# Four value products side by side, 64-row logits, gate shares applied early and tile lists read by pairs in a four-layer model on one core

### Which function is being tuned?

```python
x = x + _L0_attn_a_ref(_layernorm(x, axis=-1), ...)
x = x + _L0_ffn_ref(_layernorm(x, axis=-1), ...)
x = x + _L0_attn_b_ref(_layernorm(x, axis=-1), ...)
x = x + _L0_ffn_ref(_layernorm(x, axis=-1), ...)
...
# _L0_attn_b_ref, after the rotation of q and k
logits = jnp.einsum('btkgh,bskh->bkgts', q, k)
probs = jax.nn.softmax(logits.astype(jnp.float32), axis=-1).astype(logits.dtype)
enc = jnp.einsum('bkgts,bskh->btkgh', probs, v)
...
# _L0_ffn_ref, of one expert; combine is a token's share of each expert
gu = x @ w_gu.T
g, u = jnp.split(gu, 2, axis=-1)
h = jax.nn.silu(g) * u
return (acc + h @ w_d.T * ce[:, None], None)
```

### What does the change do?

- In the softmax attention a head pair's keys lie once in 64 rows and once more in the other 64, the logits of two heads use one half each, and the four value products of two units follow each other directly. The number of buffers for probabilities is 4, and the key transposes are halved.
- In the expert stages the share is multiplied into gate times up (two operations of VectorE a pair in place of one), and ScalarE copies the result out of PSUM; the copy of the result slots moves from behind the down product to ahead of the gating.
- The tile lists are laid out by pairs, and one register load takes two entries. The tiles of an expert are counted by an add and a shift instead of a comparison with 16 bounds.
- Seven early result scatters are issued one a slot from slot 6 on, in place of 4 (first stage) or 6 (second) in slot 12. The last sums wait for 44, 58, 65 or 72 pairs, by tile, in place of 44, 58 or 72.

```diff
-COVERED = 2 * TT * RANKS + E
+COVERED = [int(n * TT * RANKS) + (E if n < B else 0) for n in (2, 3, 3.5, B)]
...
+COVERED[-1] = TILES
...
-    def tiles_of(self, steps, dst, count, least):
+    def tiles_of(self, steps, dst, count, more):
 
         nc = self.nc
-        steps(nc.vector.tensor_tensor(self.full[:, :, :], count[:, :, None].broadcast_to([P, E, NT]),
-                                      least[:, None, :].broadcast_to([P, E, NT]), ALU.is_ge))
+        steps(nc.vector.tensor_scalar(self.counts[:, 0, :], count, float(more), None, ALU.add))
         steps.settle()
-        steps(nc.vector.tensor_reduce(dst, self.full[:, :, :], AX.X, ALU.add))
+        steps(nc.vector.tensor_scalar(self.counts[:, 1, :], self.counts[:, 0, :], P.bit_length() - 1, None,
+                                      ALU.arith_shift_right))
+        steps.settle()
+        steps(nc.vector.tensor_copy(dst, self.counts[:, 1, :]))
         steps.settle()
 
     def count_tiles(self, dve, f):
...
+            steps(nc.vector.tensor_tensor(both(self.le), twice(self.upto), iota, ALU.is_le))
+            steps(nc.vector.tensor_tensor(both(self.own), twice(self.since), iota, ALU.is_le))
             steps(nc.vector.tensor_tensor(flat(self.ahead), flat(self.begin), flat(self.since), ALU.subtract))
             steps.settle()
-            steps(nc.vector.tensor_tensor(flat(self.own), flat(self.own), flat(self.le), ALU.subtract))
...
+            steps(nc.vector.tensor_tensor(both(self.le), both(self.own),
+                                          tables.expert[:, None, 0:Q * E].broadcast_to([P, 2, Q * E]), ALU.mult))
+            steps(nc.vector.tensor_reduce(self.valid[:, :], both(self.own), AX.X, ALU.add))
+            steps.settle()
+            steps(nc.vector.tensor_reduce(self.eid[:, :], both(self.le), AX.X, ALU.add))
+            steps(nc.vector.tensor_tensor(both(self.own), both(self.own), twice(self.ahead), ALU.mult))
+            steps.settle()
...
-    LOADED = (COVERED // 2, COVERED // 2, (COVERED + TT * RANKS) // 2, PAIRS)
+    LOADED = [COVERED[sum(t >= n for n in (2 * TT, 3 * TT, 3 * TT + TT // 2))] // 2 for t in range(NT)]
...
+            return nc.values_load_multi_w_load_instructions(
+                routing.tab[at:at + 1, n, first:first + 2], engines=[engine], min_val=0, max_val=most,
+                skip_runtime_bounds_check_because="the list is clipped to the experts and their rows")[1]
+
+        def experts_of(eng, engine, u):
+            return from_list(eng, engine, u, 0, E - 1)
+
+        def rows_of(sp, u):
+            return from_list(sp, mybir.EngineType.SP, u, 2, STORED - P)
...
+                for j, row in enumerate(rows_of(sp, u)):
+                    sp.dma_start(xs[:, u % RING, j, :], xs_dram[bass.ds(row, P), :]).then_inc(loaded[u % RING], 16)
...
-                    results.wait_scattered(sp, LOADED[t // TT])
+                if t == 0 or LOADED[t] > LOADED[t - 1]:
+                    results.wait_scattered(sp, LOADED[t])
...
+            def keep_result(u):
+                act.wait_ge(down_ready, u + 1)
+                results.wait_free(act, u)
+                nc.scalar.copy(results.ys[:, results.at(u), :, :],
+                               ps[:, bank_y[u % 2], :].rearrange("p (j n) -> p j n", j=2)).then_inc(y_ready, 1)
+
...
                     silu(u - 1)
+                if 0 <= u - 4 < PAIRS:
+                    keep_result(u - 4)
                 if 0 <= u - 2 < PAIRS:
...
             def gated(u):
+                experts = experts_of(dve, mybir.EngineType.DVE, u)
+                dve.wait_ge(loaded[u % RING], 32 * (u // RING + 1))
+                results.wait_free(dve, u)
+                i = results.at(u)
+                for j in range(2):
+                    nc.vector.tensor_copy(results.slots[:, i, j:j + 1], xs[:, u % RING, j, bass.ds(experts[j] + D + E, 1)])
                 dve.wait_ge(silu_done, u + 1)
                 if u >= 2:
...
-                nc.vector.tensor_tensor(h[:, u % 2, :, 0:INTER], up, gate[:, u % 2, :, :],
-                                        ALU.mult).then_inc(h_ready, 1)
...
-            def weigh(u):
-                experts_of = [expert_of(dve, mybir.EngineType.DVE, 2 * u + j) for j in range(2)]
-                dve.wait_ge(loaded[u % RING], 32 * (u // RING + 1))
-                dve.wait_ge(down_ready, u + 1)
-                results.wait_free(dve, u)
-                i = results.at(u)
                 for j in range(2):
...
-                for j in range(2):
-                    share = xs[:, u % RING, j, bass.ds(experts_of[j] + D, 1)]
-                    ins = nc.vector.tensor_scalar(results.ys[:, i, j, :], ps[:, bank_y[u % 2], j * D:(j + 1) * D], share,
-                                                  None, ALU.mult)
-                ins.then_inc(y_ready, 1)
+                    share = xs[:, u % RING, j, bass.ds(experts[j] + D, 1)]
+                    up = ps[:, bank_gu[u % 2], j * GU + INTER:(j + 1) * GU]
+                    ins = nc.vector.scalar_tensor_tensor(out=h[:, u % 2, j, 0:INTER], in0=up, scalar=share,
+                                                         in1=gate[:, u % 2, j, :], op0=ALU.mult, op1=ALU.mult)
+                ins.then_inc(h_ready, 1)
...
+    RING = 4
+    LATE = 5
+    TURNS = 26
+    AFTER = (1, 3, 4)
...
+                if i % 2 == 0:
+                    for t in range(TT):
+                        ins = nc.tensor.transpose(ps[:, turn_bank(f, i) + 1, t * P:(t + 1) * P],
+                                                  k_stack[:, t * KV + i // 2, :], ident[:, :])
+                    ins.then_inc(k_turned, 1)
 
...
-                    ins = nc.tensor.matmul(ps[:, 2 * (u % 2) + j, :], k_t[:, 2 * g + j, st * P:(st + 1) * P],
-                                           q_t[:, 2 * g + jp, :], start=True, stop=True)
+                    rows = slice(j * SRC, (j + 1) * SRC)
+                    ins = nc.tensor.matmul(ps[:, 2 * (u % 2) + j, :], k_t[rows, g, st * P:(st + 1) * P],
+                                           q_t[rows, 2 * g + jp, :], start=True, stop=True)
...
-            def values(u, b):
-                g, st, jp = u // GROUP, u // 2 % TT, u % 2
-                if u % GROUP == 0:
...
-                pe.wait_ge(exp_done, UNITS * b + u + 1)
-                for j in range(2 * jp, 2 * jp + 2):
+                pe.wait_ge(exp_done, UNITS * b + 2 * i + 2)
+                for j in range(G):
                     ins = nc.tensor.matmul(ps[j * PAD:(j + 1) * PAD, bank_values, :], v_pad[:, st, g, :],
-                                           probs[:, u % RING, j % 2, :], start=(st == 0), stop=(st == TT - 1),
-                                           skip_group_check=True)
+                                           probs[:, (2 * i + j // 2) % RING, j % 2, :], start=(st == 0),
+                                           stop=(st == TT - 1), skip_group_check=True)
                 ins.then_inc(values_done, 1)
 
...
+                    if u >= RING - 1 and u % 2 == 1:
+                        values(u // 2 - 1, b)
+                    elif u == 1 and not first(b):
+                        values(STEPS - 1, b - 1)
...
+                    for r in range(4):
+                        nc.scalar.copy(k_rows[:, :, :, r, 0, :].bitcast(F32R), by_head(raw_k)).then_inc(k_hi, 1)
...
+                    for r in range(4):
+                        ins = nc.vector.tensor_tensor(k_rows[:, :, :, r, 1, :], by_head(raw_k), k_rows[:, :, :, 0, 0, :],
+                                                      ALU.subtract)
...
-            early = 6 if last else 4
-            if u == Routing.PLACED - 1:
-                for v in range(early):
-                    yield v
+            early = Routing.PLACED - 6
+            if 6 <= u < Routing.PLACED:
+                yield u - 6
```

More of the change, by code:

```diff
@@ L861, in __init__ @@
         self.pad_rows = sb("pad_rows", [P, ROW])
-        self.iota = sb("iota", [P, 1])
-        self.shift = sb("shift", [P, 1])
-        self.dummy = sb("dummy_row", [P, 1])
+        self.iota = sb("iota", [P, 2])
+        self.shift = sb("shift", [P, 2])
+        self.dummy = sb("dummy_row", [P, 2])
         self.first = sb("first", [P, E])
@@ L933, in __init__ @@
         self.done_tiles = sb("done_tiles", [P, E])
-        self.le = sb("le", [P, CLASSES, E])
-        self.own = sb("own", [P, CLASSES, E])
+        self.le = sb("le", [P, 2, CLASSES, E])
+        self.own = sb("own", [P, 2, CLASSES, E])
+        self.nth = self.own[:, 0, 0:TT, :]
         self.ahead = sb("ahead", [P, CLASSES, E])
[L937 to L941, removed]
+        self.eid = sb("eid", [P, 2])
+        self.valid = sb("valid", [P, 2])
+        self.row = sb("row", [P, 2])
+        self.used = self.own[:, 0, :, :]
         self.vec, self.lst = sem("vec"), sem("lst")
@@ L1173, in count_tiles @@
         if f < B - 1:
-            self.tiles_of(steps, self.covered[:, f - 1, :], self.real[:, 0, :], tables.part)
```

(133 more changed lines are left out.)

96 lines of the change are left out of this document (42 added, 54 removed).

### What does the profiler show before the change?

The page is one execution under the profiler, slowest core; times in us unless marked ns, Lnnn a source line. Parts: engine busy times, 40 slices in busy tenths (PEclk is TensorE's granted clock), DMA queues, the critical chain, the costliest instruction groups (busy, mean ns, idle before and its releaser), DMA issues. The chain is left out here.

```text
span 1202.0 us, 21193 instructions
## 1 busy us (share of the span) xinstructions
PE 975.4 (81%) x5568; PEld 702.7 (58%) x5568; DVE 694.2 (58%) x2238; ACT 478.8 (40%) x919; POOL 656.1 (55%) x653
## 2 busy tenths in 40 slices
PE   5999997842986899993499998999977876999950
PEld 4666665532875799982343444544327755999840
DVE  4657777844572355578745477564533742555785
ACT  5233465511432244431356564565533421444410
POOL 2576568776646777744610011363565366777760
PEclk9999999955999899996699999999988988999975
DMA  9800012124658777664200001024226477777967
GB/s 336 335 2 1 1 62 88 65 83 137 210 171 278 238 223 216 209 210 156 89 34 32 31 31 37 39 98 196 99 105 203 130 253 247 229 219 216 294 218 225
DMA packets 93521, 181.68 MB, mean 151 GB/s; under 512 B 19273, under 2 KB 74076, under 8 KB 93024
## 3 DMA queue, kind: packets, MB, share of 16 engines
q1 hardware_dynamic: 68832, 114.21, 30.6%
q0 software_dynamic: 24576, 66.13, 14.3%
HBM read 96.36 MB, written 92.27 MB: 157 GB/s over the span
## 5 line engine op out<-in xcount | busy, mean ns | idle before, releaser
L1287 POOL DMA_INDIRECT result_rows<-ys,result_slots x288 | 285.4, 991 | 108.5 <-issue 87.5
L983 POOL DMA_INDIRECT expert_rows<-route_rows,index x224 | 223.3, 997 | 125.9 <-issue 109.4
L1935 ACT ACTIVATE b_probs<-ps 128x1024 f32<-128x1024 f32 x128 | 131.1, 1025 | 72.7 <-PE ps L1780 65.6
L1792 PE MATMUL ps<-b_probs,b_v_pad 128*32 128x512 f32 x512 | 137.8, 621 | 4.2 <-issue 3.1
L1437 PE MATMUL ps<-w_gu,f_xts 128*128 x576 | 112.5, 341 | 7.1 <-ACT f_xts L1480 5.3
L1437 PE MATMUL ps<-w_gu,g_xts 128*128 x576 | 112.2, 340 | 3.9 <-ACT g_xts L1480 2.4
L1437 PEld LDWEIGHTS ps<-w_gu,f_xts 128*128 128x128 f32 x576 | 97.3, 199 | 9.9 <-issue 9.8
L1437 PEld LDWEIGHTS ps<-w_gu,g_xts 128*128 128x128 f32 x576 | 97.2, 199 | 7.0 <-issue 6.9
L1780 PE MATMUL ps<-b_q_t,b_k_t 128*128 128x512 f32 x256 | 93.9, 449 | 7.3 <-ACT b_probs L1935 4.3
L1480 ACT COPY f_xts<-ps 128x512 f32<-128x512 f32 x72 | 42.2, 586 | 95.3 <-PE ps L1425 95.1
L1456 PE MATMUL ps<-g_w_d,g_hts 128*128 x288 | 77.1, 392 | 3.0 <-DVE ys L1527 3.0
(11 more groups left out here) (361 smaller groups left out, 1926.0 us busy)
## 6 DMA issues: line engine op xcount, KB each, us to landing
parts<-result_rows SPq DMA_DIRECT2D x32, 896.0 KB, 4.7
f_xs<-expert_rows SPq DMA_DIRECT2D x144, 160.0 KB
g_xs<-expert_rows SPq DMA_DIRECT2D x144, 160.0 KB
expert_rows<-pad_rows SPq DMA_DIRECT2D x64, 160.0 KB
w_gu<-in_Wgu SPq DMA_DIRECT2D x1, 6144.0 KB, 17.6
expert_rows<-pad_rows SPq DMA_DIRECT2D x1, 5120.0 KB, 40.7
result_rows<-ys,result_slots POOLq DMA_INDIRECT x288, 3.4
f_w_d<-in_Wdown SPq DMA_DIRECT2D x1, 4096.0 KB, 29.7
```

Source lines behind the costliest of these rows:

```text
L983: self.nc.gpsimd.indirect_dma_start(xs, bass.IndirectOffsetOnAxis(self.index[:, f, t, r:r + 1].bitcast(U32), 0), self.x_rows(f)[:, t, :], ...
L1287: self.nc.gpsimd.indirect_dma_start(self.y_dram, bass.IndirectOffsetOnAxis(self.slots[:, i, j:j + 1].bitcast(U32), 0), self.ys[:, i, j, :] ...
L1792: ins = nc.tensor.matmul(ps[j * PAD:(j + 1) * PAD, bank_values, :], v_pad[:, st, g, :], probs[:, u % RING, j % 2, :], start=(st == 0), sto ...
L1935: nc.scalar.activation(probs[:, u % RING, :, :], ps[:, 2 * (u % 2):2 * (u % 2) + 2, :], ACT.Exp, scale=float(HD) ** -0.5).then_inc(exp_don ...
```

### How long did it take before?

| what | before |
| --- | --- |
| time, median of 3 | 1206.83 us |
| profiled execution, its own time | 1203.8 us |
| its span in the profile | 1202.0 us |
| TensorE (PE) busy | 975.4 us, 81% |
| VectorE (DVE) busy | 694.2 us, 58% |
| ScalarE (ACT) busy | 478.8 us, 40% |
| GpSimd (POOL) busy | 656.1 us, 55% |

### What happened to the run time?

The edit saved 5.0% of the run time.

The changed kernel takes 1144.01 us, median of 10 runs, beside 1205.45 us for the kernel before, also 10 runs: a ratio of 0.9495 with a 95% interval of 0.9469 to 0.9521. The profiled execution took 1141.58 us, its span is 1139.8 us, 62.2 us under the span before. A ratio compares executions taken side by side and leaves out those that are slower at a lower granted clock.

A forecast was written before the change was run, and what follows sets the result against it. The prediction took TensorE to bound the attention's steady part and VectorE's routing lists the expert stages' fronts; 45 (attention) + 18 + 20 (second and first expert stage) = 83 us gave 1124 us, range 1075 to 1165.

The forecast's parts named there:

- The attention's term: Attention's steady part: overlapping logits and value products leave ScalarE's 1.03 us as limit; 45 us counted on out of 77 us.
- the case that four values go no faster than two pairs: Attention on TensorE: four value products side by side gain nothing over two pairs; about 1150 us expected.
- The experts' term: Fronts of the expert stages: less VectorE work and list entries read once a pair; 18 us second stage, 20 us first.
- Relieving VectorE: Expert stages: moving results to ScalarE takes 0.96 us a pair off VectorE, at the price of a second small gating product.
- The last sums were forecast to keep 3.7 us a tile: Last sums: they follow at about 3.7 us a tile whatever later tiles wait for; finer waits alone bring nothing.
- The feared delay of TensorE by the result copy: Expert stages: result copy ahead of ScalarE's hidden copy delays TensorE 0.3 us in 144 pairs; without product overlap 1250 us; slower 0.03.

### Why was the prediction right, and which step failed?

**The total.** 1124 us with a range of 1075 to 1165 us was forecast; 1144.01 us was measured. Direction and range held, 20 us of the forecast gain did not come. That it is no more is in part luck: the attention gave 8 us more than forecast and the rest 29 us less, by the two traces.

**The main cause.** The kernel is 5% faster because products on separate parts of TensorE's array run side by side. The attention shortened by 53.2 us (293.4 to 240.2 us), of 62.2 us between the traces. With value products two abreast again the kernel took 1174.89 us, with this and both logits on one half of the rows 1192.59 us, and then the attention took 295.4 us, as long as in the kernel before. Four value products take 1.06 us where two took 1.05 us; two logits on separate row halves put the values 0.43 us behind instead of 0.66 us. The Trainium skill, "TensorEngine Tiling (Array Packing)", Theoretical Speedup, gives up to 2 times where a dimension is at most 64 and up to 4 times where it is at most 32. The trace agrees with that bound: the value products go twice as fast from two abreast to four (1.05 us for two, 1.06 us for four), the logits 1.5 times (0.66 to 0.43 us).

**The attention's term: the mechanism held, the size was a little low.** The forecast was 45 us out of 77 us, on the ground that ScalarE's exponential of 1.03 us would become the limit and that other work shares the units. In stretches without other work that is so: two units take 1.66 us of TensorE and 1.94 us of ScalarE. But over the whole attention ScalarE is busy for 162.3 of 240.2 us and TensorE for 197.6: a unit takes 1.88 us on average where it took 2.29, and neither engine is full, since copies, transposes and the next batch's preparation make them wait for one another. The Trainium skill's same page, PSUM Bottleneck, says that tiling speeds up TensorE and not the emptying of PSUM. The exponentials, which read PSUM, bear that out: they take 1.03 us each after as before. The prediction also priced the case that four values go no faster than two pairs, at about 1150 us; 1174.89 us with two abreast is 25 us more, close to the 29 us by which the next term fell short.

**The experts' term: this step failed, 38 us forecast, 9.0 us measured for all that lies outside the attention.** The prediction said that TensorE binds an expert stage only in its steady part, and took the 29.8 us for which VectorE is busy in a stretch of 40 us for the limit of the second stage's front, the part up to the last tile list. It left out the TensorE column of the same row: 32.1 of 40 us, so that about 8 us were the most that relief of VectorE could bring there (in the first stage, from 320 to 352 us, TensorE is busy for 25.2 of 32 us). The routing goes one step a pair, and TensorE already needed 2.82 us for a pair where nothing held it up, as the gate and up products of two pairs in the kernel before show:

```profile
956.70 1.47 PE L1437 MATMUL ps<-w_gu,g_xts 128*128 x8
959.52 1.47 PE L1437 MATMUL ps<-w_gu,g_xts 128*128 x8
```

After the change TensorE is busy for 39.4 of 41 us in this front. So little could be won: the last list came 51.2 us after the first product instead of 55.4 us, and with the results multiplied on VectorE again it was 54.3 us.

**What stands behind the front was not touched.** 32 pad stores (filler rows, one store for each expert, for which the loads of the last phase wait), entwined with the loads of 7 pairs on SyncE's queue, took 44.6 us before and 44.7 us after. Reading two list entries with one load costs 0.49 us where two reads took 0.28 us each; the pad stores, which follow each other at about 1 us, were left as they were. In the first expert stage, whose gate and up products run from 297.2 us before and not from 330 us as given ahead, the last list came 2.4 us earlier and the block took 50.3 instead of 47.8 us up to the next phase's load, so the stage kept its length (238.9 and 239.5 us). With half of the pad stores on ScalarE's queue the kernel took 1134.35 us, 8.5 us less by the ratios to the kernel before, and the two expert stages were 5.2 and 2.1 us shorter: the block is a wait that ends last there. The Trainium skill, "Trainium Kernel Development and Optimization", Key Constraints, says that issuing DMAs from several engines saves only the issuing time. That is what was short here: SyncE's block of the second stage shrank from 44.7 to 32.0 us.

**Between the stages.** The first exponential of the attention waits for the first stage's last result scatters, whose buffers its probabilities take over. From the lists of waits, before and after:

```profile
ACT L1935 <- DMA result_rows<-ys,result_slots: 7.7, 1, 7.7
```

```profile
ACT L1944 <- DMA result_rows<-ys,result_slots: 13.9, 1, 13.9
```

ScalarE came there earlier and waited 6.2 us longer. With the earlier result scatters GpSimd issued its last one 8.1 us earlier (587.65 instead of 595.79 us), but ScalarE's wait for them ended only 4.7 us earlier (593.19 instead of 597.93 us); why they took longer to land stays open. Behind the attention the trace points to GpSimd's queue once more, though no run tested it: the last of its row scatters ahead of the first load starts 12.7 us after the last value product instead of 7.4 us (847.43 and 899.97 us, less 834.7 and 892.6 us), and TensorE waits 10.98 us for that load instead of 6.73 us. Those 4.25 us are nearly all of the 4.5 us that were lost again there.

**What held.** Relieving VectorE was worth something: with results on VectorE again the kernel took 1158.79 us, 15 us more, though 6.2 of the 20.0 us between those traces lie in the attention, in unchanged code at a lower granted clock, and how much of that the results caused stays open. The last sums were forecast to keep 3.7 us a tile whatever they wait for; it is 3.8 us. The feared delay of TensorE by the result copy did not come: in the last phase it is busy for 133.3 of 134 us, and from that phase's first load to its last gate and up product it is 136.5 us (957.53 to 1094.0 us) instead of 138.4 us (1015.15 to 1153.5 us).

### What carries over to other kernels?

When a matmul fills a quarter of the array's columns or half of its rows, issue the products that fill the rest directly behind it: here two more value products cost 0.01 us, and two logits on separate halves took 0.43 us instead of 0.66 us. Before counting on relief for one engine in a stretch, read the other engines' columns of that stretch; an engine at 80% beside it leaves only the difference. And a faster front pays only as far as the next queue lets it: look for the block that is issued one entry at a time behind it.

### What was not expected of the hardware?

TensorE's granted clock was lower in the faster attention. Windows after around the attention's start (window, its length, busy us and count of PE, PEld, DVE, ACT, POOL, then granted clock, DMA share, GB/s):

```profile
580.60:594.50 13.90, 1.33 (x8) 0.76 (x8) 7.23 (x20) 1.29 (x2) 7.54 (x7) 0.56 0.60 200
594.50:599.10 4.60, 3.42 (x13) 0.81 (x13) 0.00 (x0) 4.25 (x5) 0.00 (x0) 0.50 0.00 0
599.10:610.00 10.90, 10.32 (x69) 5.22 (x66) 4.08 (x9) 8.48 (x12) 0.00 (x0) 0.99 0.01 2
```

```profile
595.56 1.71 PE L1794 MATMUL ps<-b_q_t,b_k_t 64*128 64x512 f32 x4 [13.64 <-ACT b_probs L1944]
597.20 1.93 PE L1806 MATMUL ps<-b_probs,b_v_pad 128*32 128x512 f32 x8
```

After 13.6 us of waiting TensorE starts at 0.50, the lower of its two levels (1.2 of 2.4 GHz), and four value products take 1.93 us there instead of 1.06 us. This start is not new: the kernel before begins its attention at 0.51 (599.2 to 606.0 us), where two value products take 1.92 us instead of 1.05 us:

```profile
601.45 1.92 PE L1792 MATMUL ps<-b_probs,b_v_pad 128*32 128x512 f32 x4
```

Over the attention the granted clock is 0.97 where TensorE is busy for 95% of the time (before), and 0.94, 0.90 and 0.89 in three traces of the changed attention, where it is busy for 82 to 84%; these attentions take 240.2, 242.3 and 246.4 us. With value products two abreast it is 0.96 at 93%. But a trace of 1166.4 us, with four abreast and both logits on one half of the rows, has 0.85 at 93% in an attention of 266.9 us, so the busy share alone does not tell the clock. That idleness lowered it is not shown, and what a steady clock would be worth there was not tried.
